# Summing weighted channels with one strided reduction in place of a tree of additions, with the opening reordered

### What does this kernel compute?

```python
x = x + 0.5 * ffn(layernorm(x))            # three coupling cycles over small GELU layers
x = x + attention(layernorm(x))
x = x + 0.5 * ffn(layernorm(x))

def attention(x, ...):                     # 16 heads of 8, 256 tokens, 16 channels
    Q, K, V = proj(Wq, bq), proj(Wk, bk), proj(Wv, bv)
    def wl_step(acc, wl):
        cpm, iw = wl                       # cos of the phase modulators, one weight
        m = cpm[None, :, None, None]
        scores = jnp.einsum('bhqd,bhkd->bhqk', Q * m, K * m) * SCALE
        scores = scores * jnp.cos(KERR * scores * scores)
        attn = jax.nn.softmax(scores, axis=-1)
        out = jnp.einsum('bhqk,bhkd->bhqd', attn, V)
        return acc + out * iw, None
    acc, _ = jax.lax.scan(wl_step, zeros, (cos_pm, interference_weights))
    return einsum('bse,ef->bsf', acc / 16, Wo) + bo
```

### What does the change do?

Five things are done. (1) The weighted channels are written to a buffer of their own, packed without the columns of the sums, and one tensor_reduce adds up its 8 channels, in place of additions of 128x544, 128x272 and 128x128. The transposes that refill `turned` then wait for the multiplication and no longer for the sum. (2) On VectorE the flag of the opening is read after the first two splits, and the last normalisation stands between them. (3) On TensorE values(1) goes ahead of the turn of the maxima, and the scores of batch 0 go ahead of the read of the flag; so does their copy on ScalarE. (4) The warm matmuls after the scores of batch 1 become two after the second turn of the maxima, and four after the last scores. (5) Two VectorE units move (from cell 18 to 20 in body 0, and from cell 26 to 24 in body 2), and the four blocks of natural scores of the first body are asked for in cell 0. The number of VectorE units stays at 5, 5, 5 and 6.

```diff
-WARM_COLD, WARM_LOADED, WARM_SCORES, WARM_OUTPUT, WARM_NORM = 12, 1, 4, 8, 13
+WARM_COLD, WARM_LOADED, WARM_TURNED, WARM_SCORES, WARM_OUTPUT, WARM_NORM = 12, 1, 2, 4, 8, 13
...
+    def split_part(self, dve, f, n):
...
                 opening.natural_scores(pe, 0)
                 opening.natural_scores(pe, 1)
                 opening.project(pe, 1)
+                opening.values(pe, 1)
                 opening.turn_maxima(pe, 0)
-                opening.values(pe, 1)
                 opening.natural_scores(pe, 2)
                 opening.natural_scores(pe, 3)
+                opening.scores(pe, 0)
                 s.tensor_flag = read_flag(pe, s)
 
...
                 nc.scalar.activation(table_call[:, 1:2], s.eps[:], ACT.Exp)
+                opening.keep_scores_act(act, 0)
...
-                        for done in ((), (0,), (), (2, 3))[k]:
+                        for done in ((), (0,), (), (2,))[k]:
...
+                opening.split_part(dve, 0, 0)
+                next_norm.normalise(dve, CHUNKS - 1)
+                opening.split_part(dve, 0, 1)
                 s.vector_flag = read_flag(dve, s)
-                opening.split_parts(dve, 0)
                 opening.keep_maxima(dve, 0)
                 opening.keep_maxima(dve, 1)
-                opening.split_parts(dve, 1)
+                opening.split_part(dve, 1, 0)
+                opening.split_part(dve, 1, 1)
...
-OFFLOADED = ((8, 14, 18, 26, 30),) + ((6, 14, 18, 26, 30),) * 2 + ((6, 12, 16, 20, 24, 28),)
+OFFLOADED = ((8, 14, 20, 26, 30), (6, 14, 20, 26, 30), (6, 14, 18, 24, 30), (6, 12, 16, 20, 24, 28))
...
-AT_FIRST = (("natx", (0, 0, 1, 1)), ("peakx", (2, 2)), ("st1", (3, 3, 4, 4)), ("k", (5,)), ("q", (6,)), ("v", (8,))) + AT[5:]
+AT_FIRST = (("natx", (0, 0, 0, 0)), ("peakx", (2, 2)), ("st1", (3, 3, 4, 4)), ("k", (5,)), ("q", (6,)), ("v", (8,))) + AT[5:]
...
-        part = sb("part", [P, 8, HPP, HD])
+        weighted = sb("weighted", [P, WL // 2, 8 * HPP * HD])
+        part = sb("part", [P, 8 * HPP * HD])
...
-                s.opening.keep_scores_act(act, 0)
...
-                s.opening.scores(pe, 0)
                 s.opening.scores(pe, 1)
-                keep_warm(nc, s, psum[:, 0, :], WARM_SCORES)
                 s.opening.turn_maxima(pe, 1)
+                keep_warm(nc, s, psum[:, 4, :], WARM_TURNED)
                 s.opening.scores(pe, 2)
                 s.opening.scores(pe, 3)
+                pe.wait_ge(s.first_kept, BPH)
+                keep_warm(nc, s, psum[:, 2, :], WARM_SCORES)
...
-                        dve.wait_ge(folded, i * 4 + g // 4)
+                        dve.wait_ge(fold_step, 2 * (i * 4 + g // 4))
...
                 def weight(i, half):
 
-                    n = i * 16 + half * 4
-                    dve.wait_ge(fold_step, n + 1)
-                    nc.vector.tensor_tensor(both, both, gain[:].rearrange("p w c (j o) -> p (w c) j o", o=1)
+                    h = i * 4 + half
+                    dve.wait_ge(fold_step, 2 * h + 1)
+                    dve.wait_ge(folded, h)
+                    nc.vector.tensor_tensor(weighted[:].rearrange("p w (c j d) -> p (w c) j d", j=HPP, d=HD), both,
+                                            gain[:].rearrange("p w c (j o) -> p (w c) j o", o=1)
                                             .to_broadcast([P, 64, HPP, HD]), ALU.mult).then_inc(fold_step, 1)
 
                 def tree(i, half):
 
                     h = i * 4 + half
-                    n = i * 16 + half * 4
-                    for k, n8 in enumerate((32, 16)):
-                        dve.wait_ge(fold_step, n + 2 + k)
-                        nc.vector.tensor_tensor(flat[:, 0:n8, 0:HPP * V1 - 1], flat[:, 0:n8, 0:HPP * V1 - 1],
-                                                flat[:, n8:2 * n8, 0:HPP * V1 - 1], ALU.add).then_inc(fold_step, 1)
-                    dve.wait_ge(fold_step, n + 4)
-                    to = att[:, :, (half // 2) * 16:(half // 2) * 16 + 16].rearrange("p c (j d) -> p c j d", d=HD)
-                    pair = both[:, 0:8], both[:, 8:16]
+                    dve.wait_ge(fold_step, 2 * h + 2)
+                    to = att[:, :, (half // 2) * 16:(half // 2) * 16 + 16]
+                    channels = weighted[:].rearrange("p w (c m) -> p c m w", c=8)
                     if half % 2 == 0:
-                        nc.vector.tensor_tensor(to, *pair, ALU.add).then_inc(folded, 1)
+                        nc.vector.tensor_reduce(to, channels, AX.X, ALU.add).then_inc(folded, 1)
                     else:
-                        nc.vector.tensor_tensor(part[:], *pair, ALU.add).then_inc(part_ready, 1)
+                        rows = part[:].rearrange("p (c m) -> p c m", c=8)
+                        nc.vector.tensor_reduce(rows, channels, AX.X, ALU.add).then_inc(part_ready, 1)
                         dve.wait_ge(part_ready, i * 2 + (half + 1) // 2)
                         dve.wait_ge(folded, h)
-                        nc.vector.tensor_tensor(to, to, part[:], ALU.add).then_inc(folded, 1)
+                        nc.vector.tensor_tensor(to, to, rows, ALU.add).then_inc(folded, 1)
```

More of the change, by code:

```diff
@@ L347, in high_parts @@
                                       scale=col(self.s.params, mask)).then_inc(self.high, 1)
[L349 to L355, removed]
+    def split_part(self, dve, f, n):
+        to, bias = ((self.s.km, GKA), (self.s.qs, GQB))[n]
+        dve.wait_ge(self.high, 2 * f + n + 1)
+        self.nc.vector.scalar_tensor_tensor(out=self.half(to, f), in0=self.psum[:, 2 * f + n, :],
+                                            scalar=self.s.group(0, bias, 1), in1=self.masked[:, 2 * f + n, :],
+                                            op0=ALU.add, op1=ALU.subtract).then_inc(self.split, 1)
     def natural_scores(self, pe, b):
@@ L1608, in fold @@
                             then(nc.vector.tensor_tensor(acc, acc, more, ALU.add))
-                        then(nc.vector.tensor_tensor(part[:], both[:, w0 * 8:w0 * 8 + 8], both[:, w0 * 8 + 8:w0 * 8 + 16],
+                        rows = part[:].rearrange("p (c j d) -> p c j d", j=HPP, d=HD)
+                        then(nc.vector.tensor_tensor(rows, both[:, w0 * 8:w0 * 8 + 8], both[:, w0 * 8 + 8:w0 * 8 + 16],
                                                      ALU.add))
-                        then(nc.vector.tensor_tensor(to, to, part[:], ALU.add))
+                        then(nc.vector.tensor_tensor(to, to, rows, ALU.add))
                     dve.wait_ge(folded, (BODIES - 1) * 4 + 3)
```

### What does the profiler show before the change?

One profiled execution on the slowest core, in us unless ns is written; L12 is line 12 of the kernel. 1 busy time (PEld: TensorE's weight loads), 2 busy tenths in 40 slices (PEclk: granted clock), 3 DMA queues, 4 the chain that ended last, 5 costly groups with the idle time before them and its releaser, 6 DMA issues. The chain is left out here.

```text
span 519.8 us, 8502 instructions; the slowest of 8 cores (516.3 to 519.8 us)
## 1 busy us (share of the span) xinstructions
PE 405.1 (78%) x3363; PEld 159.3 (31%) x3363; DVE 480.5 (92%) x637; ACT 479.6 (92%) x393; POOL 16.0 (3%) x36
## 2 busy tenths in 40 slices
PE   6998789796797897776777977767776666667796
PEld 4555433222332232221222232222221211112553
DVE  6887599999999999999999999999999999999765
ACT  4767899999998999999999999999999999999385
POOL 4022000000000000000000000000000000000200
PEclk9998599987988999999999999999999999999998
DMA  6000000000000000000000000000000000000001
GB/s 168 3 1 0 1 1 2 1 1 0 1 1 0 1 3 0 1 1 0 1 1 0 1 3 1 0 1 1 0 1 1 1 2 1 0 1 1 2 2 41
DMA packets 1912, 3.25 MB, mean 6 GB/s; under 512 B 208, under 2 KB 1488, under 8 KB 1872
## 3 DMA queue, kind: packets, MB, share of 16 engines
q1 hardware_dynamic: 1872, 2.71, 1.9%
HBM read 2.18 MB, written 0.52 MB: 5 GB/s over the span
## 5 line engine op out<-in xcount | busy, mean ns | idle before, releaser
L1254 ACT ACTIVATE ex<-st 128x2048 f32<-128x2048 f32 x230 | 414.6, 1911 | 2.5 <-DVE st L1481 2.0
L1362 PE MATMUL att_psum<-ex,v_now 128*32 128x512 f32 x2016 | 248.7, 617 | 83.4 <-ACT ex L1254 70.5
L1362 PEld LDWEIGHTS att_psum<-ex,v_now 128*32 128x32 f32 x2016 | 56.4, 112 | 228.1 <-ACT ex L1254 126.6
L1521 DVE SCALAR_TENSOR_TENSOR frac<-frac,bits 128x2048 f32<-128x2048 f32 x21 | 48.1, 2289 | 0.4
L1528 DVE SCALAR_TENSOR_TENSOR ex<-ex,frac 128x2048 f32<-128x2048 f32 x21 | 48.1, 2288 | 0.3
L1517 DVE SCALAR_TENSOR_TENSOR ex<-frac 128x2048 f32<-128x2048 f32 x21 | 47.5, 2262 | 0.1
L1540 DVE STREAM_TRANSPOSE turned<-att_psum 128x512 f32<-128x512 f32 x63 | 44.2, 706 | 1.3
L1467 DVE TENSOR_REDUCE peak<-att_psum 128x4 f32<-128x1024 f32 x28 | 33.4, 1216 | 3.1 <-PE att_psum L435 3.1
L1481 DVE COPY st<-att_psum 128x1024 f32<-128x1024 f32 x28 | 33.2, 1218 | 0.0
L1509 DVE TENSOR_SCALAR bits<-st,chan_bits 128x2048 uint32<-128x2048 f32 x21 | 26.7, 1272 | 0.9
L1513 DVE TENSOR_SCALAR frac<-bits 128x2048 uint32<-128x2048 uint32 x21 | 25.8, 1228 | 0.7
(11 more groups left out here) (196 smaller groups left out, 422.9 us busy)
## 6 DMA issues: line engine op xcount, KB each, us to landing
groups<-in_groups_dram SPq DMA_DIRECT2D x1, 656.0 KB, 7.7
x<-in_x_dram SPq DMA_DIRECT2D x4, 128.0 KB, 4.3
out_dram<-x SPq DMA_DIRECT2D x4, 128.0 KB, 1.7
early<-in_early_dram SPq DMA_DIRECT2D x1, 392.0 KB, 6.0
late<-in_late_dram SPq DMA_DIRECT2D x1, 320.0 KB, 8.0
params<-in_params_dram SPq DMA_DIRECT2D x1, 167.0 KB, 3.8
params<-in_params_dram SPq DMA_DIRECT2D x1, 82.5 KB, 4.9
```

The source lines that it names most:

```text
L1254: nc.scalar.activation(to.rearrange("p b k q -> p (b k q)"), rows.rearrange("p b k q -> p (b k q)"), ACT.Exp, scale=scale).then_inc(exp_do ...
L1362: ins = nc.tensor.matmul(psum[STRIP * b:STRIP * (b + 1), bank, :], v_now[:, b, kc, h * HPP + jj, :], ex[:, slots[0]:slots[1] + 1:slots[1] ...
L1521: nc.vector.scalar_tensor_tensor(out=m, in0=m, scalar=QW, in1=power, op0=ALU.add, op1=ALU.mult).then_inc(pass_done, 1)
```

### How long did it take before?

| | |
|---|---|
| median of 3 runs | 520.5 us (520.02 to 520.88) |
| the profiled execution, its time | 521.65 us |
| its span (slowest core, 0) | 519.8 us |
| spans of the 8 cores | 516.3 to 519.8 us |
| VectorE (DVE) busy | 480.5 us, 92% of the span |
| ScalarE (ACT) busy | 479.6 us, 92% |
| TensorE (PE) busy | 405.1 us, 78% |
| GpSimd (POOL) busy | 16.0 us, 3% |
| exponentials of 128x2048 on ACT | 230, 414.6 us |

### Faster or slower?

About level: a run takes 0.41% more time than it did.

The changed kernel takes 523.6 us (median of 6 runs, 522.3 to 524.0), the kernel before 520.8 us beside it (6 runs, 520.0 to 521.5). The ratio is 1.0041, with a 95% interval of 1.0031 to 1.0051: 0.4% slower, where 1.2% faster was forecast. Of the kernel with the reduction alone the profiled execution, and of the repeat of the changed kernel two of four executions, fell into a slower state that any kernel can show, so no stage is read from the first and no ratio given for the second.

A forecast was written before the change was run, and what follows sets the result against it. ScalarE was taken to bound the kernel between the first and last full exponential, VectorE's work counting only where waited for. The terms: 520.5 - 1.9 - 1.0 - 2.0 - 1.1 = 514.5 us, range 511.5 to 518.0.

The forecast's parts named there:

- What bounds the kernel: Between first and last full exponential: ScalarE bounds, running 230 almost without gap; VectorE savings count only where ScalarE or tail waits.
- The length of the reduction: In each of 15 folds on VectorE: one 1024-element reduction takes 1215 ns, replacing three additions, 3.7 us less in all.
- The rival with its price: Strided reduction at half pace, about 2.4 us each: VectorE 14.5 us more, 6 absorbed, about 529 us; chance of slower 0.08.
- The opening: Before the first full exponential: ScalarE's 1.86 us wait for VectorE's score copies goes, and earlier copies save 1.0 us more.
- The wait of 2.0 us in ScalarE's stream: After the opening: ScalarE's single 2.02 us wait for VectorE's score copies goes, through shorter folds and four blocks asked for earlier.
- The tail: At the end of the attention: VectorE's 1.1 us backlog in taking up the last output goes, as VectorE is freer.

### Why was the prediction wrong?

The forecast was 514.5 us; the kernel took 523.6 us, 0.4% more than before.

**The main cause.** The strided tensor_reduce takes 2.01 us, and the three additions that it replaces took 1.46 us. With 15 folds VectorE has 8.3 us more to do, in a kernel where it was as busy as ScalarE (92% of the span both) and had little slack to hide them. With only the additions put back the changed kernel ran at 0.9932 of the time before in place of 1.0041, so the reduction costs 5.7 us; put alone into the kernel before, it cost 5.9 us. Some 1.2 us of this came through TensorE's clock, as told below.

**What bounds the kernel** was right only as long as VectorE keeps up. The prediction held that ScalarE bounds the attention and that VectorE's work counts where someone waits for it. After the change the waits of ScalarE between the first full exponential and the last grew from 2.5 to 4.6 us on the slowest core (2.4 to 4.2 us by the median core). A first wait for products apart (0.4 to 0.6 us, see below), they are for VectorE's score copies, or for products late in the attention, a wait that is not there with the additions put back. The backlog at the end grew from 1.1 to 2.9 us.

**The length of the reduction** is the step that failed. The prediction took 1215 ns from the reduction of the maxima, of the same size, "if the new strided read from SBUF keeps that pace". It does not: 2012 ns. The old reduction reads neighbours, the new one steps over 128 elements of four bytes each time. With the same data laid out so that the 8 channels are neighbours, the same reduction took 1208 ns. The Trainium skill states a rule for this in its page "SBUF — State Buffer", section "Door 1: The DMA port swizzle (why `[64,N]` ≈ `[32,N]`)": SBUF is read in lines of 16 bytes, and "how far you can stride for free depends on dtype: 4 fp32". The traces here agree on both sides of that: 1208 ns for 1024 elements at a stride of one, 2012 ns at a stride of 128; and a multiplication that writes at a stride of 8 elements took 1127 ns for 512, where one that writes runs of 8 neighbours took 693 ns. No run here tries strides between one and 8 elements.

**The rival with its price** had the right mechanism at too high a size: it set the strided reduction at half the pace, 2.4 us, and the time at 529 us, with a chance of 0.08. The measured pace lies two thirds of the way from the forecast to that. The rival's own working, with 8.3 us in place of 14.5 us, gives 520.5 + 8.3 - 6 = 522.8 us, 0.8 us under the time measured. The chance was too small: the whole saving hung on one duration that no row had for that access pattern.

**The opening** was right: 2.9 us were forecast (1.9 for the wait in the middle of the half exponentials, 1.0 for the earlier start), and the first full exponential starts 2.4 us earlier in the median of the cores, 3.6 us between the two slowest. The wait of 1.86 us was not on all cores: five of the eight had it before, one had 0.82 us, and two had none and gained only the earlier start.

**The wait of 2.0 us in ScalarE's stream** did not go. In the changed kernel it is 1.4 to 2.5 us by core (median 1.5, before 2.2), and a second one of 0.8 to 0.9 us has joined it. It was not only the fold: with the additions put back 0.7 to 1.7 us of it stay, and with a reduction shortened to 1.3 us (three of eight channels left out of the sum) 0.5 to 1.1 us on six cores and none on two. So the prediction took off 2.0 us where about 1.1 us (with the additions) or 1.5 us (with the short reduction) go by the median core. To this comes a wait of 0.4 to 0.6 us for the first products of TensorE, which the prediction did not foresee. On most cores it stands in every profile of a kernel that asks for all four early blocks of scores in cell 0, whatever the fold; that these blocks cause it is argued from their place ahead of the first product, and was not tried alone.

**The tail** was right in kind and went the other way because VectorE was later, not freer. With the reduction at 1.3 us the last transpose of a product starts 0.37 us after its input in place of 1.16 us: 0.8 of the 1.1 us were there to be had. That kernel is at 0.9924 of the time before; the forecast, at nearly the same length of the reduction, said 0.9885. So about two thirds of the forecast gain (by the interval of 0.9896 to 0.9952, between 0.4 and 0.9 of it) existed at that length. A part of the rest can lie in the 0.1 us by which even the shortened reduction is longer than the 1215 ns of the forecast, 1.5 us over 15 folds.

**What the prediction lacked** is TensorE's clock. VectorE's backlog leaves TensorE idle for 2.4 to 3.1 us ahead of the output projection, where it was 1.2 to 1.35 us. In the 4 us behind it the granted clock was at its lower level, 1.2 GHz, for part or all of the time on 7 of 8 cores, and 2.4 GHz on all of them before. On the slowest core the output projection took 1.26 us in place of 0.74, and the stage to the end 1.7 us longer than on the slowest core before. Six more warm matmuls (matmuls whose result nobody reads) in that gap brought the clock back to 1.00 on all cores and the kernel from 1.0041 to 1.0017. By the page "TensorE: Matmul & The Clock Gate" of the Trainium skill, section "What's actually happening", the clock has two levels and follows how busy TensorE has lately been. The trace agrees: on the slowest core 1.00 behind the 1.32 us of idle before, and 0.50 behind the 3.06 us after.

The sum, between the slowest core of either profile: 3.6 us won up to the start of the first full exponential; 2.4 us lost from there to the end of the last exponential, 1.7 us more on the way to the transposed output of the attention, 1.7 us more to the end. That is 2.2 us net, as the spans say (522.0 - 519.8).

### What carries over to other kernels?

Fewer instructions are not less time: price the new instruction from a row with the same access pattern, not only the same operation and size, and where no such row exists let the range and the chances say so. Moving the stride from the read of one instruction to the write of another moved the cost and did not remove it. Where two engines are equally busy, expect most of the work added to one to come out in the time (5.7 to 5.9 of 8.3 us here), but measure it: a further 3.5 us of VectorE's work, with the strided write, showed no further time. A backlog at a stage's end is paid a second time if matmuls that keep the clock up were counted for the old gap.

### What did the runs show that I had not expected?

- A reduction of 1024 four-byte elements takes 1.21 us whether it reads neighbours in PSUM in 4 groups or neighbours in SBUF in 128 groups of 8, and 2.01 us at a stride of 128 elements. At that stride 640 elements took 1.32 us; from the two sizes one more element at the stride costs 1.8 ns, an estimate.
- An idle stretch of TensorE of 1.35 us left the clock at 2.4 GHz on every core; after stretches of 2.4 to 3.1 us it had fallen on 7 of 8 cores in one execution, and after 2.3 to 3.1 us on 6 of 8 in another. In the kernel with the strided write the stretch was 2.0 to 2.3 us, and the clock had fallen on 4 of 8 cores.
- The reduction and the rest of the change (opening, early blocks, moved units) acted almost independently: +5.9 us and -3.5 us alone make +2.4 us, and together they gave +2.1 us (0.41% of 520.8).
